# Two 64x128 tensor engine tiles in place of four 64x64 tiles, in the second block matmul of a two-layer AFNO kernel

## The chip, the cores and the metric

The kernel runs on one core of a Trainium2 chip. The metric is the device time of one execution in microseconds (us), from its first to its last instruction and what lies around that. Three executions took 1629.14, 1629.23 and 1629.48 us; their median is 1629.23 us. A difference of about 0.2% (3.3 us) is what a measurement of this kernel can tell from none.

## What is computed

Two layers, one after the other, on x of shape (2, 128, 128, 128) (image, height, width, channel), all in fp32. Each layer is an AFNO block (a filter in the Fourier domain) followed by an MLP:

```
h  = layer_norm(x, n1_g, n1_b)
xf = rfft2(h, axes=(1, 2), norm='ortho')      # 128 x 65 frequencies, complex
xf -> (.., 8 blocks, 16 channels)
o1r = relu(xr @ w1[0] - xi @ w1[1] + b1[0])   # per block, 16x16 weights
o1i = relu(xi @ w1[0] + xr @ w1[1] + b1[1])
o2r = o1r @ w2[0] - o1i @ w2[1] + b2[0]       # per block, 16x16 weights
o2i = o1i @ w2[0] + o1r @ w2[1] + b2[1]
y   = irfft2(softshrink(o2r) + 1j * softshrink(o2i)) + h
h   = y + x
out = gelu(layer_norm(h) @ mw1 + mb1) @ mw2 + mb2 + h
```

The change touches the computation of o2r and o2i alone.

## The kernel before, in words

The work is four steps (layer 0 on image 0, layer 0 on image 1, then layer 1 on both). Each step has five stages on TensorE, in this order: `dft_w` (L581, transform along the width), `filter_` (the transform along the height and the block matmuls), `idft_h` (L724), and `mlp`, which holds the last inverse transform (L743 to L749), the transposes (L757), the first MLP product (L763 to L765) and the second (L797). Everything is written out by hand: the order of a queue is the order of the code, and engines hand work to each other by semaphores that count.

`filter_` goes through 17 pairs of spectra. A pair p is two spectra, q = 0 and 1, each of four frequencies of the width (pair 1 has one frequency). For each pair:

- `dft_h` (L591, TensorE): 4 matmuls for each q, 128x128 tiles, transform along the height, into PSUM banks 0 and 1.
- ACT copies them to `gsb` (L871).
- `mix1` (L611, TensorE): 16 matmuls on tiles of 64x64 (pairs 0 and 1 also use tiles of 32x64), the first block matmul, into banks 2 and 3.
- ACT applies bias and relu (L878) into `osb`: 128 partitions (two groups g of 64), for each q and frequency i the 128 positions k of the height.
- `mix2` (L649, TensorE): the second block matmul. `osb` is the stationary operand (what is loaded into the array), `w2s` (64 partitions x 64) the moving one. The output goes to bank 4 + 2(p mod 2) + g: partitions are the positions k, columns the real and imaginary channels.
- DVE adds the bias (L1119), clips (L1121), subtracts (L1134 or L1125): the softshrink. The result goes to `arena`, which `idft_h` reads.

The order on TensorE inside the stage is, after a start, `mix1(p+1)`, `mix2(p)`, `dft_h` for pair p+3, and so on; after pair 4 there are two more matmuls (`edges`, L688). The waits of `mix2(p)` are: the DVE must have read what pair p-2 left in the banks (`v_out`), and ACT must have written `osb` of this q (`o_out`). Its last matmul signals `m2_mm` for both q; ACT's relu of pair p+1 and DVE's L1119 of pair p wait for it.

A logical fp32 matmul is two weight loads (LDWEIGHTS) and two matmul instructions (MATMUL) in the trace. So a `mix2` of four frequencies, 32 logical matmuls, has 64 of each in the profile.

Of the kernel before, what the change touches and what calls it, by code (L numbers as in the profile page):

```python
# [45 lines left out]
HALF = C // 2  # L46
# [9 lines left out]
GROUP = 4  # L56
# [97 lines left out]
def afno(nc, x, consts, params, out):  # L154
    ctx = ExitStack()
    with ctx:
        top = [(nc.sbuf_base + 63) // 64 * 64]

        def at(name, shape, offset, dtype=F32):
            return nc.alloc_sbuf_tensor_at(name, shape, dtype, offset=offset)  # L160

        def size(shape):
            return int(np.prod(shape[1:])) * 4

        def sb(name, shape, dtype=F32):
            offset = top[0]
            top[0] = (offset + size(shape) + 31) // 32 * 32
            return at(name, shape, offset, dtype)
# [43 lines left out]
        w2s = sb("w2s", [P, 2, 2, QUART])  # L212
# [24 lines left out]
        osb = at("osb", [P, 2, GROUP, P], o); o += size(osb.shape)  # L237
# [29 lines left out]
        ps = ctx.enter_context(nc.psum_tensor("ps", [P, 8, 512], F32))  # L267
# [271 lines left out]
        def _(pe):  # L539
# [96 lines left out]
            def mix2(s, p):  # L636
                kws = 1 if p == 1 else GROUP
                if s == 0 and p == 1:
                    pe.wait_ge(r_dve, R_DVE)
                if p >= 2:  # L640
                    pe.wait_ge(v_out, UNITS * s + 2 * p - 2)
                for q in range(2):
                    pe.wait_ge(o_out, UNITS * s + 2 * p + q + 1)
                    for i in range(kws):
                        at_ = GROUP * HALF * q + HALF * i
                        for c in range(2):
                            for g in range(2):
                                own_rows, k = slice(HALF * g, HALF * (g + 1)), slice(HALF * c, HALF * (c + 1))
                                mm = pe.matmul(ps[k, 4 + 2 * (p % 2) + g, at_:at_ + HALF], osb[own_rows, q, i, k],  # L649
                                               w2s[own_rows, q].rearrange("p r c -> p (r c)"), start=True, stop=True)  # L650
                mm.then_inc(m2_mm, 2)

            def filter_(s):
                for cg in (CGROUPS // 2 - 2, CGROUPS // 2 - 1):
                    evicted(s, cg)
                pe.wait_ge(x_out, X_CREDIT + TILES * s - (s > 0))
                dft_h(s, 0)
                for cg in (CGROUPS - 2, CGROUPS - 1):
                    evicted(s, cg)
                dft_h(s, 1)  # L660
                pe.wait_ge(spec_done, 1 + s // IMAGES)
                mix1(s, 0)
                for q in range(2):
                    dft_h(s, 4 + q)
                for p in range(PAIRED):
                    if p + 1 < PAIRED:
                        mix1(s, p + 1)
                    if p == EDGE_PAIR + 1:
                        pe.wait_ge(y_done, (UNITS + 1) * s + 2 * EDGE_PAIR + 2)
                    mix2(s, p)  # L670
                    if p == EDGE_PAIR:
                        edges(s)
                    if p + 3 < PAIRED:
                        for q in range(2):
                            dft_h(s, 2 * p + 6 + q)
                if s:
                    fc1_held(s, 0)
                    fc1_held(s, 1)
                else:
                    pe.wait_ge(v_out, UNITS * s + UNITS - 2)  # L680
                    keep_warm(8, 6)
# [895 lines left out]
```

## Time and profile before

| | |
|---|---|
| median of three executions | 1629.23 us |
| the profiled execution | 1629.48 us |
| its span | 1627.7 us |
| PE (matmul) busy | 1556.1 us, 96% |
| PEld (weight load) busy | 1379.1 us, 85% |
| DVE busy | 990.3 us, 61% |
| ACT busy | 889.3 us, 55% |
| POOL busy | 620.4 us, 38% |
| L649 (`mix2`) MATMUL | x4160, 73.3 us busy |

The busy time of a group is the time in which at least one of its instructions ran; TensorE's instructions overlap, so the mean duration of one times the count is far more than the busy time. The chain of waits (the chain of work that ended last) gives each piece of time to one instruction only, and so it is the better place to see what a block costs.

### The profile page before, as it was taken

To read this page: it belongs to the slowest core of one execution; us is meant where nothing else is said; L and a number is where in the kernel's file an instruction comes from. 1 tells how busy PE (TensorE), PEld (TensorE's weight loads), DVE (VectorE), ACT (ScalarE), POOL (GpSimd) and SP (SyncE) were. 2 spreads that over 40 slices of the span, in tenths; PEclk is the share of its full clock that TensorE was granted. 3 is DMA by queue.
4 is the path that set the end of the run, shared out by engine and by line. 5 is a ranking of instruction groups with operands and counts; after the bars stand their busy time and mean duration, and the time that the engine had idled before them with its cause. 6 is when DMAs were issued, how large, how long until landed. Compare 5 with 4: busy or idle time off the path is not lost.

```text
span 1627.7 us, 43919 instructions
## 1 busy us (share of the span) xinstructions
PE 1556.1 (96%) x16132; PEld 1379.1 (85%) x16132; DVE 990.3 (61%) x2433; ACT 889.3 (55%) x1638; POOL 620.4 (38%) x782
## 2 busy tenths in 40 slices
PE   0999999999999899999999989999999989999999
PEld 0987888888998788888898888888889879888888
DVE  7967556656537665665655766565663675555553
ACT  5544366666534356666643436666662443666665
POOL 5800046776800017677660003667673000111111
PEclk9999999999999999999999999999999999999999
DMA  8410713333300062333420052333331006011111
GB/s 225 172 45 3 241 49 107 104 99 119 98 15 3 9 240 86 108 101 99 124 79 2 3 203 66 104 110 97 104 111 46 3 3 207 27 39 32 32 39 46
DMA packets 168583, 138.30 MB, mean 85 GB/s; under 512 B 10882, under 2 KB 132484, under 8 KB 168452
## 3 DMA queue, kind: packets, MB, share of 16 engines
q1 hardware_dynamic: 167268, 136.24, 26.6%
q8 instruction: 96, 1.57, 0.4%
q10 hardware_dynamic: 1184, 0.20, 0.1%
q14 instruction: 35, 0.29, 0.1%
HBM read 69.30 MB, written 67.11 MB: 84 GB/s over the span
## 4 chain that ended last, share of the span: by engine, by line
PE 93%; DVE 3%; ACT 1%; SPq 1%; DMA 1%; issue 1%; POOL 0%; ACTq 0%; DVEq 0%
PE ps L797 27%; PE ps L591 8%; PE ps L611 8%; PE ps L581 7%; PE ps L763 7%; PE ps L765 7%; PE ps L724 7%; PE ps L764 7%; PE ps L757 3%; PE ps L649 3%; PE ps L743 3%; PE ps L749 3%; SPq L431 1%; DMA first<-in_x_dram 1%; PE ps L779 1%
## 5 line engine op out<-in xcount | busy, mean ns | idle before, releaser
L797 PEld LDWEIGHTS ps<-mw,gel 128*128 128x128 f32 x4000 | 520.6, 191 | 42.3
L797 PE MATMUL ps<-mw,gel 128*128 128x128 f32 x4000 | 523.7, 274 | 0.0
L907 ACT ACTIVATE gel<-ps,mb1f 128x512 f32<-128x512 f32 x500 | 343.7, 687 | 250.6 <-PE ps L765 219.7
L1473 POOL TENSOR_TENSOR arena<-arena,mb2rep 128x512 f32<-128x512 f32 x125 | 160.2, 1282 | 634.5 <-ACT hn L893 634.5
L763 PE MATMUL ps<-hth,mw1h 128*128 128x512 f32 x512 | 259.7, 507 | 4.5 <-DVE vsb L1119 1.7
L1462 POOL TENSOR_SCALAR arena<-xnext,rstd,shift 128x128 f32<-128x128 f32 x360 | 159.4, 462 | 207.6 <-DVE shift L1356 207.6
L893 ACT ACTIVATE hn<-arena,shift,rstd 128x128 f32 (+1 forms) x512 | 221.6, 483 | 16.8 <-DVE shift L1356 16.8
L765 PE MATMUL ps<-hth,mw1l 128*128 128x512 f32 x512 | 202.1, 395 | 0.0
L764 PE MATMUL ps<-htl,mw1h 128*128 128x512 f32 x512 | 200.8, 392 | 0.0
L1203 DVE TENSOR_TENSOR arena<-ps,arena 128x512 f32 (+1 forms) x60 | 41.5, 691 | 252.0 <-PE ps L749 233.4
L871 ACT COPY gsb<-ps 128x512 f32<-128x512 f32 x128 | 69.1, 589 | 159.1 <-PE ps L611 153.0
L1220 DVE TENSOR_TENSOR htl<-ps,hth 128x512 fp32r<-128x512 f32 x128 | 88.2, 689 | 97.5 <-ACT hth L901 97.5
L1119 DVE TENSOR_TENSOR vsb<-ps,b2cols 128x512 f32<-128x512 f32 (+1 forms) x136 | 90.3, 664 | 88.2 <-PE ps L649 88.2
L611 PE MATMUL ps<-gsb,w1s 64*64 64x252 f32 (+5 forms) x2304 | 128.0, 359 | 9.2 <-ACT osb L878 6.2
L591 PE MATMUL ps<-cst,arena 128*128 128x128 f32 x1024 | 131.3, 281 | 2.3 <-ACT gsb L871 2.0
L1420 POOL TENSOR_TENSOR gz<-arena,gain 128x512 f32<-128x512 f32 x96 | 123.8, 1290 | 7.0
L591 PEld LDWEIGHTS ps<-cst,arena 128*128 128x128 f32 x1024 | 119.8, 191 | 6.9 <-ACT gsb L871 2.5
L581 PE MATMUL ps<-cst,arena 128*128 128x128 f32 x1024 | 121.4, 282 | 0.9 <-POOL arena L1433 0.9
L581 PEld LDWEIGHTS ps<-cst,arena 128*128 128x128 f32 x1024 | 120.9, 196 | 1.0 <-DVE arena L1085 1.0
L724 PEld LDWEIGHTS ps<-cst,arena 128*128 128x128 f32 x1024 | 115.3, 192 | 7.2 <-DVE arena L1134 6.2
L724 PE MATMUL ps<-cst,arena 128*128 128x128 f32 x1024 | 116.0, 275 | 4.7 <-DVE arena L1134 4.7
L901 ACT CAST hth<-ps 128x512 fp32r<-128x512 f32 x128 | 75.2, 587 | 80.1 <-PE ps L757 80.1
(111 smaller groups left out, 2125.6 us busy)
## 6 DMA issues: line engine op xcount, KB each, us to landing
arena<-aside SPq DMA_DIRECT2D x128, 256.0 KB, 4.8
aside<-gz SPq DMA_DIRECT2D x96, 256.0 KB, 3.0
between<-xout SPq DMA_DIRECT2D x62, 256.0 KB, 2.3
out_dram<-xout SPq DMA_DIRECT2D x62, 256.0 KB, 2.3
xnext<-between SPq DMA_DIRECT2D x60, 256.0 KB, 3.0
aside<-first SPq DMA_DIRECT2D x32, 256.0 KB, 2.3
xnext<-in_x_dram SPq DMA_DIRECT2D x30, 256.0 KB, 3.1
first<-in_x_dram SPq DMA_DIRECT2D x1, 960.0 KB, 7.4
```

The costliest lines, as they stand in the source:

```text
L581: mm = pe.matmul(ps[:, 2 + cg % 4, P * i:P * i + P], rows_of(s)[:, (GROUP * cg + i) // 2, :, i % 2], FW, start=True, stop=True)
L591: mm = pe.matmul(ps[:, q, P * i:P * i + P], spec_of(s)[:, GROUP * b + i, q].rearrange("p g r c -> p (g r c)"), FH, start=True, stop=True)
L611: mm = pe.matmul(to[:, :, dst[0]:dst[1]], w1s[own_rows, kind, q].rearrange("p r c -> p (r c)"), gsb[own_rows, q, j0:j1, src[0]:src[1]], st ...
L724: mm = pe.matmul(ps[:, cg % 4, P * i:P * i + P], y_of(s)[:, q, ch, :], IH, start=True, stop=True)
L763: pe.matmul(bank, h, hth[:, r % 2, :], start=True, stop=False)
L764: pe.matmul(bank, h, htl[:, r % 2, :], start=False, stop=False)
L765: pe.matmul(bank, l, hth[:, r % 2, :], start=False, stop=True).then_inc(f1_mm, 1)
L797: mm = pe.matmul(ps[:, r % 2, P * i:P * i + P], gel[:, r % 2, m, P * i:P * i + P], mw2[:, s // IMAGES, m, :], start=(m == 0 and i == 0), s ...
L893: ins = act.activation(hn[:, r % 2, i, :], row, ACT.Identity, bias=shift[:, r // 2, r % 2 * ROWS + i:r % 2 * ROWS + i + 1], scale=rstd[:, ...
L907: act.activation(gel[:, r % 2, m, :], ps[:, 2 + m % 2], ACT.Gelu, bias=mb1f[:, s // IMAGES, m:m + 1]).then_inc(gelu_out, 1)
L1462: ins = pool.tensor_scalar(zrow(s + 1, h0 + k), pairs(xnext[:, r, k, :]), rstd[:, r // 2, row:row + 1], shift[:, r // 2, row:row + 1], ALU ...
L1473: pool.tensor_tensor(t, t, b, ALU.add).then_inc(mb2_done, 1)
```

## The change

`mix2` gives up its split of the stationary operand into two halves of 64 columns (c = 0, 1). Each matmul now loads 64 partitions x 128 columns of `osb` and writes all 128 partitions of its bank. The two groups g stay two matmuls, one on the array's upper 64 rows and one on its lower 64. The offset `at_` is written in another way and has the same value (256 q + 64 i). The number of logical matmuls of four frequencies goes from 32 to 16, over the kernel from 2080 to 1040, and of instructions in the trace from 4160 to 2080 of each kind. Operands, banks, waits and signals are the same, and so is every other engine's code.

```diff
                     for i in range(kws):
-                        at_ = GROUP * HALF * q + HALF * i
-                        for c in range(2):
-                            for g in range(2):
-                                own_rows, k = slice(HALF * g, HALF * (g + 1)), slice(HALF * c, HALF * (c + 1))
-                                mm = pe.matmul(ps[k, 4 + 2 * (p % 2) + g, at_:at_ + HALF], osb[own_rows, q, i, k],
-                                               w2s[own_rows, q].rearrange("p r c -> p (r c)"), start=True, stop=True)
+                        for g in range(2):
+                            own_rows = slice(HALF * g, HALF * (g + 1))
+                            at_ = 2 * HALF * 2 * q + HALF * i
+                            mm = pe.matmul(ps[:, 4 + 2 * (p % 2) + g, at_:at_ + HALF], osb[own_rows, q, i, :],
+                                           w2s[own_rows, q].rearrange("p r c -> p (r c)"), start=True, stop=True)
```

TensorE's queue before, at the start of `filter_` in the first step: `mix1(1)` (L611), `mix2(0)` (L649), `dft_h` (L591), `mix1(2)`, `mix2(1)`. The shape is the output's.

```order
12 L611 MATMUL ps<-gsb,w1s 64x65 x4
13 L611 MATMUL ps<-gsb,w1s 64x63 x12
14 L649 MATMUL ps<-w2s,osb 64x64 x32
15 L591 MATMUL ps<-cst,arena_51 128x128 x8
16 L611 MATMUL ps<-gsb,w1s 64x4x65 x4
17 L611 MATMUL ps<-gsb,w1s 64x4x63 x12
18 L649 MATMUL ps<-w2s,osb 64x64 x8
```

The same place now, where the line of `mix2` is L648:

```order
12 L611 MATMUL ps<-gsb,w1s 64x65 x4
13 L611 MATMUL ps<-gsb,w1s 64x63 x12
14 L648 MATMUL ps<-w2s,osb 128x64 x16
15 L591 MATMUL ps<-cst,arena_51 128x128 x8
16 L611 MATMUL ps<-gsb,w1s 64x4x65 x4
17 L611 MATMUL ps<-gsb,w1s 64x4x63 x12
18 L648 MATMUL ps<-w2s,osb 128x64 x4
```

Nothing moved: each block of `mix2` stands where it stood, with half as many matmuls of twice the output partitions.

## Rows read from the trace of the kernel before

**Rows 1.** The page: busy time, and TensorE's granted clock.
```profile
PE 1556.1 (96%) x16132; PEld 1379.1 (85%) x16132; DVE 990.3 (61%) x2433; ACT 889.3 (55%) x1638; POOL 620.4 (38%) x782
...
PEclk9999999999999999999999999999999999999999
```
**Rows 2.** The page: chain of waits, share by engine.
```profile
PE 93%; DVE 3%; ACT 1%; SPq 1%; DMA 1%; issue 1%; POOL 0%; ACTq 0%; DVEq 0%
```
**Rows 3.** Chain, steady filter, step 0, then step 1: start us, us, what.
```profile
95.22 1.98 PE ps L591 x16
97.20 1.87 PE ps L611 x32
99.07 0.93 PE ps L649 x64
...
498.31 1.06 PE ps L688 x4
499.37 1.78 PE ps L591 x16
```
**Rows 4.** Timeline of PE around 492.4 us, three windows: start, duration, what.
```profile
492.42 0.24 PE L649 MATMUL ps<-w2s,osb 64*64 64x64 f32 x4
...
492.42 0.29 PE L649 MATMUL ps<-w2s,osb 64*64 64x64 f32 x8
...
492.42 1.11 PE L649 MATMUL ps<-w2s,osb 64*64 64x64 f32 x64
```
**Rows 5.** Groups by line and form, weight loads: count, busy us, mean ns.
```profile
L591 PEld LDWEIGHTS ps<-cst,arena 128*128 128x128 f32 x1024 | 119.8, 191 | 6.9 <-ACT gsb L871 2.5 <-issue 0.8
...
L649 PEld LDWEIGHTS ps<-w2s,osb 64*64 64x64 f32 x4160 | 73.2, 135 | 11.5 <-DVE vsb L1119 4.3
...
L611 PEld LDWEIGHTS ps<-gsb,w1s 32*64 32x64 f32 x256 | 4.4, 132 | 1.6 <-issue 1.1
```
**Rows 6.** Timeline at 195 us, L734: full-width weights, one moving column.
```profile
194.98 0.95 PE L734 MATMUL ps<-columns,mw1raw 128*128 128x1 f32 x8
...
194.87 0.97 PEld L734 LDWEIGHTS ps<-columns,mw1raw 128*128 128x128 f32 x8
```
**Rows 7.** Chain, longest pieces: full-width tiles with 128 moving columns.
```profile
46.30 30.39 PE ps L581 x256
...
163.55 23.49 PE ps L724 x208
```
**Rows 8.** Chain, step 1, the filter's first pairs.
```profile
477.61 0.62 PE ps L611 x32
478.23 1.09 PE ps L649 x64
...
481.30 1.92 PE ps L611 x32
...
483.25 0.59 ACT gsb L871
```
**Rows 9.** Timeline, step 1, dft_h after mix2(1).
```profile
483.88 2.05 PE L591 MATMUL ps<-cst,arena 128*128 128x128 f32 x16 [0.47 <-ACT gsb L871]
```
**Rows 10.** Timeline, step 1, the filter's last pairs and idft_h.
```profile
550.32 1.14 PE L649 MATMUL ps<-w2s,osb 64*64 64x64 f32 x64
551.53 0.69 DVE L1119 TENSOR_TENSOR vsb<-ps,b2cols 128x512 f32<-128x512 f32 x1 [0.53 <-PE ps L649]
...
552.26 0.43 DVE L1121 TENSOR_SCALAR csb<-vsb 128x512 f32<-128x512 f32 x1
...
552.42 1.18 PE L649 MATMUL ps<-w2s,osb 64*64 64x64 f32 x64 [0.96 <-ACT osb L878]
552.72 0.69 DVE L1134 TENSOR_TENSOR arena<-vsb,csb 128x512 f32<-128x512 f32 x1
...
555.11 0.68 DVE L1119 TENSOR_TENSOR vsb<-ps,b2cols 128x512 f32<-128x512 f32 x1
...
557.04 3.17 PE L724 MATMUL ps<-cst,arena 128*128 128x128 f32 x26 [1.26 <-DVE arena L1134]
```

## The prediction, made before the changed kernel ran

> **What bounds the kernel now.** I read the page first. TensorE is busy 96% of the span and its clock is granted in full in all 40 slices, the 2.4 GHz level [rows 1]. The chain of waits lies on PE for 93% [rows 2]. So a microsecond of PE inside the filter is very likely a microsecond of the kernel, and the question is which of the blocks of `mix2` lie on that chain.
>
> Next the chain in the steady part of the filter. The reader is to see a pattern without a hole: L591 1.98 us, L611 1.87 us, L649 0.93 us, then L591 again [rows 3]. That is one pair in 4.78 us, all PE. No other engine appears, so here a longer or shorter L649 moves all that follows one for one.
>
> Then the two ends of the stage, where other engines do appear. At the start, `mix2(0)` (1.09 us, x64) is followed on the chain by L591 and, at 481.30, by L611 without a wait; but the next `dft_h` comes after an ACT copy, not after `mix2(1)` [rows 8], and PE had idled 0.47 us for it [rows 9]. So `mix2(1)`, the short one, has 0.47 us to spare. At the end, `mix2(15)` (550.32) releases DVE at 551.53, where DVE had idled 0.53 us; DVE then works without a pause through four rounds of softshrink until `idft_h` starts at 557.04 [rows 10]. `mix2(16)` (552.42, 1.18 us) ends at 553.60 and its reader on DVE starts at 555.11: 1.5 us to spare [rows 10]. So of 17 blocks a step, 15 full ones lie on the path (pairs 0 and 2 to 15): 60 in the kernel. The blocks of pairs 1 and 16 are covered.
>
> **The change, part by part.** What a block does now: 64 matmuls in 0.93 us [rows 3], 14.5 ns each on average. How they come shows what limits them. Four matmuls take 0.24 us together though one takes 0.22 by itself (their spread is some 20 ns, 7 ns from one start to the next), eight take 0.29 us [rows 4]: the fifth starts only about 55 ns after the first. So four tiles run side by side, and a round of four takes (1.11 - 0.24) / 15 = 58 ns [rows 4]; 16 rounds are 0.93 us. The round is not limited by issue (the four starts lie within 20 ns, then nothing starts for nearly 40) but by what each tile does: 64 moving columns, and a weight load of 64 columns.
>
> The change keeps the moving columns at 64 for each matmul, has two tiles in place of four, and so keeps the number of rounds: 32 instructions over 2 tiles, 16 rounds. What doubles is the width of each weight load, 64 to 128 columns.
>
> What does a load of 128 columns cost? L734 shows it alone: 128-column weights with one moving column, so that the matmul is next to nothing. Eight loads take 0.97 us and one lasts 0.19, so they follow each other every (0.97 - 0.19) / 7 = 111 ns [rows 6]. L724, with the same weights and 128 moving columns, has one matmul every 23.49 / 208 = 113 ns [rows 7]: load and matmul of one tile do overlap, and the longer of the two sets the pace. A 64-column load fits into the 58 ns round of today. The duration of one load says the same: 191 ns for 128 columns, 135 for 64, and 132 for 64 columns on only 32 rows [rows 5]. 64 more columns are 56 ns more, and half the rows are nothing less. So I expect a load of 64 rows and 128 columns to take what a full one takes.
>
> The two groups g, on different rows, load side by side today: with four tiles in one round of 58 ns, two of them share their columns, and two loads of 56 ns in a row would not fit. I assume that this holds for the wider tile. Then a round is 111.5 ns, a block 16 x 111.5 = 1.78 us, and it costs 1.78 - 0.93 = 0.85 us more. Sixty blocks: 51.1 us.
>
> **The switch of tile shape.** L591 takes 1.98 us after the 64x64 tiles of L649, but 1.78 us after L688, which has full-width tiles too [rows 3]: going from 64x64 to 128x128 costs 0.20 us. `mix2(0)`, which comes after `mix1(1)` with its 32x64 tiles, takes 1.09 us where the others take 0.93 [rows 3, 8]: a change of the row size alone costs 0.16 us. Until now L611 and L649 had one shape, 64x64; now there is a border between them, new in pairs 2 to 15 (in pair 0 there was one before, pair 16 comes after no `mix1`): 14 a step, 56 in all. No row shows the border from 64x64 to 64x128. Bounds: from nothing to 0.20 us, and since the border behind `mix2` changes as well, down to 0.20 us less than now for each of 60 blocks, if leaving 64x128 for 128x128 were free. I take the nearest row, 0.16 us, and the leaving as today: 56 x 0.16 = 9.0 us.
>
> The Trainium skill has a rule here that speaks against this change: "TensorEngine Tiling (Array Packing)", section "Key Properties", says that a change of the tiling mode, not of the tile alone, drains the engine. The 1.98 against 1.78 us of L591 agrees with it; by that rule the new border costs something, and the border behind `mix2` stays what it is.
>
> **What else moves.** Nothing on ACT, DVE, POOL or the queues is touched. Behind a longer `mix2(p)` wait DVE's L1119 and ACT's relu of pair p+1, which wait for its last matmul. ACT's relu then has the 1.98 us of L591 as before, and DVE, which needs about 3.6 us for a pair (two times 0.69, 0.43 and 0.69 us [rows 10]), gets a longer period: no new wait. Pair 1 grows by 4 rounds x 53 ns + 0.16 = 0.37 us, below its 0.47 us of cover; pair 16 by 0.85, below 1.5. Both cost nothing; without the cover they would cost (0.37 + 0.85) x 4 = 4.9 us. The clock stays full, as PE gets busier and not idler.
>
> Sum: 51.1 + 9.0 = 60.1 us. On the profiled execution, 1629.5 us (a span of 1627.7 and 1.8 around it), that is 1689.6; it lies 0.3 us above the median of the runs, so the forecast is 1689 us. The steady pair goes from 4.78 to 5.79 us.
>
> Its own range: with no cost at the new border 1680; with leaving free as well, 1668. Upwards, 0.20 at the border adds 2.2 us, and a pace like that of L581, 30.39 / 256 = 118.7 ns [rows 7], adds 60 x 16 x 7.2 ns = 6.9: 1699. I put 1668 to 1702.
>
> **The rivals.**
>
> *The load does not matter, the round stays at 58 ns.* If a load takes its time by the number of weights (64x128 is half of 128x128), not by columns, the block stays at 0.93 us and only the borders cost: 1629 to 1638 us. For it: no row shows a 64x128 load. Against: 32x64 and 64x64 loads last the same [rows 5].
>
> *Faster: the instructions are what limits.* If the 14.5 ns for an instruction is a fixed price of issuing a load and a matmul, half as many need 32 x 14.5 = 0.46 us, 0.47 less; 60 blocks are 28 us, so 1601, or 1610 with the new borders. It decides from the point where a round of two takes less than 58 - 0.16 / 16 = 48 ns. For it: the mean per instruction is small enough to be such a price. Against: the starts inside a round are 7 ns apart [rows 4], so issue can go twice as fast.
> "TensorE: Matmul & The Clock Gate" of the Trainium skill, section "Wait — 56ns, not 53.3ns?", gives a floor of about 25 ns from one matmul's start to the next, however small they are. By that floor halving the count would help, an estimate of 64 x 25 = 1.6 us down to 0.8; the trace does not agree, as 64 take 0.93 us.
>
> *The two row halves do not load side by side at this width.* Then 32 loads follow each other: 32 x 111.5 = 3.57 us, 2.64 more. 60 x 2.64 + 9 = 167, and pairs 1 and 16 come out of their cover (0.3 and 1.1 us a step, some 6 in all): 1802 us. For it: today each half of the columns may have a path of its own, and one wide tile would share it. Against: the two rows of one half do overlap today.
>
> *Load and matmul of a tile no longer overlap.* The round is then 111.5 + 53 = 165 ns, the block 2.63 us: 60 x 1.70 + 9 = 111, 1741 us. Against: they overlap in L724 and in today's L649.
>
> **How the numbers follow.** The forecast's case 0.80, the round stays 0.07 (0.03 of it within 0.2%, 0.04 above), faster 0.04, no side-by-side 0.05, no overlap 0.04. A measurement of this kernel tells about 0.2% from no change, 3.3 us. So faster 0.04, same 0.03, slower 0.93. The likeliest case's own range leaves 0.2 outside, so it is the range: 1668 to 1702 us.
>
> **What would show it.** In the profile after: L648 with x2080 of each kind; a mean load of about 191 ns in place of 135; in the chain 1.8 to 1.95 us for L648 x32, and L591 still 1.98; in the timeline, two matmuls close together, and the next two some 111 ns later. DVE's idle time ahead of L1119 grows by nearly what the kernel does. Wrong would be: a round of 58 ns (the first two rivals), of 165 or of 223 (the last two), L591 below 1.98 (leaving got cheaper), or the growth of pairs 1 and 16 appearing on the chain.

## The result: 4.1% slower, with the profile after

The changed kernel takes 1696.67 us (median of four, 1692.47 to 1697.93) against 1629.36 of the kernel before (now four executions, 1629.14 to 1630.52). The ratio is 1.0407, 95% interval 1.0387 to 1.0426. The forecast was 1689 us with a range of 1668 to 1702.

| | before | after |
|---|---|---|
| profiled execution, its span | 1629.48, 1627.7 us | 1697.23, 1695.4 us |
| mean granted clock over the span | 1.000 | 0.991 |
| `mix2` MATMUL | x4160, 73.3 us busy | x2080, 135.3 us busy |
| one steady pair on the chain | 4.78 us | 5.78 us |

The page of the kernel after, its lines for the busy time, the clock and the chain, and the two groups of `mix2`, whose line is now L648; they answer to [rows 1, 2, 5]:

```profile
PE 1632.8 (96%) x14052; PEld 1439.7 (85%) x14052; DVE 989.6 (58%) x2433; ACT 893.5 (53%) x1638; POOL 618.5 (36%) x782
...
PEclk9999999999999899999999999999999999999999
...
PE 95%; DVE 1%; ACT 1%; SPq 1%; DMA 1%; issue 0%; POOL 0%; ACTq 0%; DVEq 0%
...
L648 PEld LDWEIGHTS ps<-w2s,osb 64*128 64x128 f32 x2080 | 125.8, 193 | 27.6 <-issue 23.1
...
L648 PE MATMUL ps<-w2s,osb 64*128 64x64 f32 x2080 | 135.3, 281 | 3.8 <-ACT osb L877 3.8
```

2080 instructions fewer of each kind, and PE is busy for 77 us more. A load on 64 rows and 128 columns lasts 193 ns, nearly what a full one takes (191 in [rows 5]), where one of 64 columns takes 135. One digit of the clock fell from 9 to 8.

The chain of waits of the kernel after in the steady part of step 1 (start us, us, what), to be read beside [rows 3]:

```profile
507.96 0.78 PE ps L591 x7
508.75 1.87 PE ps L611 x32
510.62 1.93 PE ps L648 x32
512.55 1.98 PE ps L591 x16
514.53 1.87 PE ps L611 x32
516.41 1.93 PE ps L648 x32
518.34 1.06 PE ps L687 x4
```

L591 and L611 are what they were. `mix2` grew from 0.93 to 1.93 us, and the pair from 4.78 to 5.78. There is still no other engine in the pattern. Inside the block the matmuls now start in twos, 7 ns apart, and the next two start 105 to 112 ns later.

### The profile page after: what moved, and what is told of

Its sections match the earlier page's. It is cut to its first block, busy times and chain, and to the rows that moved or that the text cites. A ratio compares the mean times of both kernels' runs of the same rounds, so it can differ in the third digit from the quotient of the medians.

```text
span 1695.4 us, 39759 instructions
## 1 busy us (share of the span) xinstructions
PE 1632.8 (96%) x14052; PEld 1439.7 (85%) x14052; DVE 989.6 (58%) x2433; ACT 893.5 (53%) x1638; POOL 618.5 (36%) x782
## 4 chain that ended last, share of the span: by engine, by line
PE 95%; DVE 1%; ACT 1%; SPq 1%; DMA 1%; issue 0%; POOL 0%; ACTq 0%; DVEq 0%
PE ps L796 26%; PE ps L648 8%; PE ps L591 7%; PE ps L611 7%; PE ps L581 7%; PE ps L762 7%; PE ps L764 7%; PE ps L723 7%; PE ps L763 7%; PE ps L756 3%; PE ps L742 3%; PE ps L748 3%; SPq L431 1%; DMA first<-in_x_dram 1%; PE ps L778 1%; DVE pst L1069 0%
## 5 line engine op out<-in xcount | busy, mean ns | idle before, releaser
L762 PE MATMUL ps<-hth,mw1h 128*128 128x512 f32 x512 | 261.4, 511 | 2.8 <-DVE htl L1219 1.5
L764 PE MATMUL ps<-hth,mw1l 128*128 128x512 f32 x512 | 203.5, 397 | 0.0
L1118 DVE TENSOR_TENSOR vsb<-ps,b2cols 128x512 f32<-128x512 f32 (+1 forms) x136 | 90.2, 663 | 150.4 <-PE ps L648 150.4
L648 PEld LDWEIGHTS ps<-w2s,osb 64*128 64x128 f32 x2080 | 125.8, 193 | 27.6 <-issue 23.1
L1219 DVE TENSOR_TENSOR htl<-ps,hth 128x512 fp32r<-128x512 f32 x128 | 88.1, 689 | 97.6 <-ACT hth L900 97.6
L648 PE MATMUL ps<-w2s,osb 64*128 64x64 f32 x2080 | 135.3, 281 | 3.8 <-ACT osb L877 3.8
L611 PE MATMUL ps<-gsb,w1s 64*64 64x252 f32 (+5 forms) x2304 | 129.3, 362 | 9.0 <-ACT osb L877 5.9
L591 PE MATMUL ps<-cst,arena 128*128 128x128 f32 x1024 | 131.3, 281 | 0.8 <-ACT gsb L870 0.2
L591 PEld LDWEIGHTS ps<-cst,arena 128*128 128x128 f32 x1024 | 119.8, 191 | 5.5 <-ACT gsb L870 1.1
L877 ACT ACTIVATE osb<-ps,vectors 128x512 f32<-128x512 f32 (+1 forms) x136 | 83.5, 666 | 76.7 <-PE ps L648 65.2
L581 PE MATMUL ps<-cst,arena 128*128 128x128 f32 x1024 | 121.4, 282 | 1.3 <-POOL arena L1432 1.3
L581 PEld LDWEIGHTS ps<-cst,arena 128*128 128x128 f32 x1024 | 120.9, 196 | 1.4 <-DVE arena L1084 1.4
```

The source lines that it names most:

```text
L581: mm = pe.matmul(ps[:, 2 + cg % 4, P * i:P * i + P], rows_of(s)[:, (GROUP * cg + i) // 2, :, i % 2], FW, start=True, stop=True)
L591: mm = pe.matmul(ps[:, q, P * i:P * i + P], spec_of(s)[:, GROUP * b + i, q].rearrange("p g r c -> p (g r c)"), FH, start=True, stop=True)
L611: mm = pe.matmul(to[:, :, dst[0]:dst[1]], w1s[own_rows, kind, q].rearrange("p r c -> p (r c)"), gsb[own_rows, q, j0:j1, src[0]:src[1]], st ...
L648: mm = pe.matmul(ps[:, 4 + 2 * (p % 2) + g, at_:at_ + HALF], osb[own_rows, q, i, :], w2s[own_rows, q].rearrange("p r c -> p (r c)"), start ...
L762: pe.matmul(bank, h, hth[:, r % 2, :], start=True, stop=False)
L764: pe.matmul(bank, l, hth[:, r % 2, :], start=False, stop=True).then_inc(f1_mm, 1)
```

## The experiments

### Half the instructions, narrow tiles

The kernel before, with one of the two column halves left out from pair 4 on:

```diff
-                        for c in range(2):
+                        for c in range(2 if p < 4 else 1):
                             for g in range(2):
```

> The kernel before with only c = 0 from pair 4 on: half the matmuls of mix2 are left out there (positions 64 to 127 stay as an earlier pair left them), tiles stay 64x64, so 32 instructions of each kind on two tiles instead of 64 on four. It has the count of the changed kernel with the narrow load. Theory (the round sets the pace, whatever the number of tiles in it): 16 rounds of 58 ns, the block stays at 0.93 us, the kernel at 1629. Rival (a price per instruction of 14.5 ns): the block falls to 0.47 us, 48 x 0.47 = 22 us, 1607.

Measured: 1628.97 us (ten runs), ratio 0.9996 (0.9987 to 1.0006). The chain of this kernel, one pair:

```profile
507.28 0.93 PE ps L649 x32
508.21 1.98 PE ps L591 x16
510.20 1.87 PE ps L611 x32
```

32 instructions take the 0.93 us that 64 took [rows 3]. Here the time of the block goes by the number of rounds, 16 in both kernels, and not by the number of instructions. The rival on the faster side falls with this: it was the only one that could have made the change a gain.

### A quarter of the moving columns

The changed kernel, with 16 moving columns in place of 64 from pair 4 on, the loads as they are:

```diff
+                    n = HALF if p < 4 else HALF // 4
...
-                            mm = pe.matmul(ps[:, 4 + 2 * (p % 2) + g, at_:at_ + HALF], osb[own_rows, q, i, :],
-                                           w2s[own_rows, q].rearrange("p r c -> p (r c)"), start=True, stop=True)
+                            mm = pe.matmul(ps[:, 4 + 2 * (p % 2) + g, at_:at_ + n], osb[own_rows, q, i, :],
+                                           w2s[own_rows, q].rearrange("p r c -> p (r c)")[:, 0:n], start=True, stop=True)
```

> The changed kernel with 16 moving columns in place of 64 in each matmul of mix2 from pair 4 on (three quarters of the second block product are left out there; DVE reads what an earlier pair left). Loads as before. Theory (the load of 128 columns sets the round): the round stays 111 ns, the block 1.93 us, the kernel at 1690 to 1700 us apart from the clock. Rival (the load is hidden and the moving side or the sum of both sets it): 48 columns x 2 passes at 2.4 GHz are 40 ns less in each of 16 rounds, 0.64 us less in 48 blocks on the path, 31 us: 1666 us.

Measured: 1700.12 us (two runs), with a mean granted clock of 0.988. The timeline around the block of pair 4, the first with 16 columns, then two pieces of the chain: a block of pair 2, which still has 64 columns, and one of a later pair, which has 16:

```profile
520.84 1.86 PEld L649 LDWEIGHTS ps<-w2s,osb 64*128 64x128 f32 x32 [0.38 <-issue]
520.84 1.96 PE L649 MATMUL ps<-w2s,osb 64*128 64x16 f32 x32
```
```profile
509.34 1.93 PE ps L649 x32
...
533.27 1.89 PE ps L649 x32
535.16 1.98 PE ps L591 x16
```

With the form 64x16 the block takes 1.89 us in place of 1.93. Three quarters of the moving columns are gone and 0.04 us of a block is won, where the rival expected 0.64: the weight load sets the round. The kernel as a whole is not faster than the changed one; its mean clock is lower, 0.988 against 0.991.

### The row halves in turn

The changed kernel with the two loops exchanged:

```diff
-                    for i in range(kws):
-                        for g in range(2):
+                    for g in range(2):
+                        for i in range(kws):
```

> The changed kernel with the loop over g outside the loop over i: the four matmuls of one row half come one after the other, then the four of the other. Same instructions, same results. Theory (loads of the two row halves run side by side, and the queue does not look far ahead): now most loads follow one another on one tile, so a block of mix2 goes from 1.93 us towards 32 x 111.5 ns = 3.6 us, and the kernel from 1697 towards 1795 us. Rival (the halves never ran side by side, or the queue finds the other half by itself): block and time unchanged, 1697.

Measured: 1744.64 us (two runs), ratio 1.0702 (1.0681 to 1.0724). The chain:

```profile
507.97 2.53 PE ps L648 x32
510.50 1.98 PE ps L591 x16
...
518.99 2.53 PE ps L648 x32
```

The block goes from 1.93 to 2.53 us, 0.60 more by order alone. So the two row halves do load side by side when they alternate, and an order that puts the four matmuls (eight loads in the trace) of the same half in a row loses a part of it. But only a part: all in turn would be 3.57 us, and 3.7 with the border. Neither theory had this right. In the block at 518.92 us the loads start at 0, 108, 217, 329 and 441 ns, one by one, and then at 501, 552, 609 and 664 ns, two in each 111 ns. The likely reading is that TensorE works ahead with the other half while it is still busy with the first; the records don't say which half a load is for, so that is argued and not shown.

Of the 48 us over the changed kernel, 60 x 0.60 = 36 are the blocks. Most of the remaining 12 goes with the clock, whose mean was 0.986. From the end of `dft_w` to the start of `idft_h` the first three steps take 115.0 to 116.5 us, with 14 to 17 us at the lower level there and just behind. The fourth has 3.4 us at it and takes 111.2. That is 9.5 us more than the 101.7 of the kernel with both holes filled (below), in which that stage keeps its full clock, and 15 blocks of 0.60 are 9.0.

### What a border costs

Two kernels that differ in order alone. Both do one q of every block with wide tiles and the other with 64x64 tiles:

```diff
                     pe.wait_ge(o_out, UNITS * s + 2 * p + q + 1)
+                    if q == 1:
+                        for i in range(kws):
+                            for g in range(2):
...
+                    else:
+                        for i in range(kws):
...
+                            for c in range(2):
```

and the same with `q == 0`. With q = 1 wide the tiles go 64x64 (L611), 64x64, 64x128, 128x128. With q = 0 wide they go 64x64 (L611), 64x128, 64x64, 128x128: one border more.

> The kernel before with the changed mix2 for q = 1 only: each block is 32 instructions on 64x64 tiles, then 16 on 64x128 tiles. Theory (111.5 ns against 58 a round, and 0.15 us for the border from 64x64 to 64x128, which now lies inside the block): block 8 x 58 + 8 x 111.5 ns + 0.15 = 1.51 us, 0.58 more than before, 60 x 0.58 = 35 us: about 1664 us, more if the clock dips. Rival (the border from 64x64 to 64x128 costs nothing and the changed block was slow for another reason): block 1.36 us, 1655.

> The same with the changed mix2 for q = 0 only: 16 instructions on 64x128 tiles, then 32 on 64x64. The same instructions as in the kernel with q = 1 wide, and one border more (64x64 to 64x128 ahead of the block, 64x128 to 64x64 inside it). Theory (each border costs about 0.15 us): 0.15 us a block more than with q = 1 wide, 60 x 0.15 = 9 us: about 1673 us. Rival (borders between tiles of 64 rows cost nothing, only those to 128 rows do): the same time as with q = 1 wide.

Measured: 1668.14 us (two runs) and 1672.72 us (two runs). The chain with q = 1 wide (L657 is the 64x64 body, L649 the wide one):

```profile
520.40 0.46 PE ps L657 x32
520.87 1.04 PE ps L649 x16
521.90 1.98 PE ps L591 x16
```

and with q = 0 wide:

```profile
521.79 1.04 PE ps L649 x16
522.83 0.62 PE ps L657 x32
523.46 1.98 PE ps L591 x16
```

1.50 against 1.66 us for the same instructions: the extra border is 0.16 us. It is paid by the instructions that stand behind it: the same 32 narrow ones take 0.46 us behind tiles of their own shape and 0.62 behind wider ones. The border is extra in pairs 2 to 15 alone, as in pair 0 both kernels come from the 32x64 tiles of `mix1(1)`. The medians lie only 4.6 us apart, not 56 x 0.16 = 9.0, and the granted clock goes with that: 0.995 in the profiled run with q = 1 wide, 1.000 with q = 0 wide. In step 0, where both have the full clock all through the filter, the stage takes 95.3 and 97.6 us from the end of `dft_w` to the start of `idft_h`: 2.3 more, which is 14 x 0.16.

### The clock at the end of the filter

The changed kernel takes 7 us more than the 60 that blocks and borders explain. The trace shows a lower clock in it at the end of the filter in each step. The kernel after from 569 to 593 us, at the end of the filter of step 1, in stretches (length, busy us and count of PE, PEld, DVE, ACT, POOL, granted clock, DMA share, GB/s):

```profile
575.90:579.30 3.40, 1.88 (x34) 1.70 (x36) 2.00 (x4) 1.65 (x3) 0.00 (x0) 0.97 0.00 0
579.30:582.70 3.40, 3.40 (x37) 2.26 (x31) 1.53 (x3) 0.00 (x0) 0.00 (x0) 0.53 0.00 0
582.70:586.10 3.40, 2.46 (x44) 2.35 (x42) 1.88 (x4) 1.26 (x2) 0.00 (x0) 0.97 0.03 5
586.10:592.90 6.80, 6.80 (x36) 6.10 (x35) 5.17 (x9) 1.59 (x3) 0.00 (x0) 0.51 0.00 1
```

Before each fall PE had a hole: 1.52 us before `mix1(16)`, 0.94 us before `mix2(16)`. In the other three steps the clock falls once, behind the second hole. The kernel before has these holes too (1.54 us, and 0.96 in [rows 10]) and its clock stays up. What PE did in the low stretches shows in the chain of the kernel after:

```profile
578.60 3.26 PE ps L611 x32
581.86 2.27 PE ps L648 x32
...
584.21 0.70 ACT osb L877
584.90 0.14 issue
585.04 2.94 PE ps L648 x32
587.98 0.72 PE ps L762
...
590.84 9.21 PE ps L723 x74
```

`mix1(16)` takes 3.26 us here and 1.94 in the steps where its clock is up. `mix2(16)` takes 2.94. It stands on the chain, and `idft_h` (L723) follows the first MLP product (L762 to L764) without a hole, where before PE idled 1.26 us for DVE [rows 10]. In all four steps of the profiled run `mix2(16)` is on the chain and no hole is left ahead of `idft_h`: with the low clock the block of pair 16 has come out of its cover.

The test fills the holes with matmuls that nobody reads:

```diff
+                if p == PAIRED - 1:
+                    keep_warm(6, 0)
                 if p:
                     pe.wait_ge(o_out, UNITS * s + 2 * p)
...
                 if p >= 2:
                     pe.wait_ge(v_out, UNITS * s + 2 * p - 2)
+                if p == PAIRED - 1:
+                    keep_warm(3, 0)
```

> The changed kernel with matmuls whose result nobody reads in TensorE's two holes at the end of the filter: 12 instructions before mix1(16) (hole of 1.5 us) and 6 before mix2(16) (hole of 0.94 us), each shorter than its hole. Theory (the 7 to 8 us that the changed kernel takes beyond the 60 of longer blocks and borders are the four stretches at the clock's lower level, which follow holes at the end of the filter; with the holes filled the clock stays up): clock 1.000, 1689 to 1690 us. Rival (the clock falls because of the wide blocks themselves, or the extra time is not the clock's): 1697 us or a little more.

Measured: 1689.4 us (four runs, 1689.23 to 1690.47), ratio 1.0363 (1.0346 to 1.038), clock 0.999. The chain of this kernel over the same place (L808 are the fillers, L613 is `mix1`, L652 is `mix2`, L1122 DVE's first instruction of a softshrink):

```profile
575.39 1.93 PE ps L652 x32
577.32 1.53 PE ps L808 x12
578.86 1.87 PE ps L613 x32
580.73 1.96 PE ps L652 x32
...
582.71 0.70 DVE vsb L1122
...
587.47 0.70 DVE arena L1137
588.18 0.04 issue
588.22 5.85 PE ps L727 x50
```

`mix1(16)` is back at 1.87 us, `mix2(16)` is off the chain, which ends the stage on DVE as in the kernel before, and 18 matmul instructions more in each step make the kernel 7.3 us faster. 1689.4 is 59.9 us above the 1629.48 that the kernel before took on the same chip. From the end of `dft_w` to the start of `idft_h` step 1 takes 101.7 us against 86.9 before and 104.3 in the changed kernel. One low stretch of 3.4 us is left in this kernel, in step 0 behind `idft_h`.

Two more kernels fill one hole each.

> The changed kernel with only the hole of 1.5 us before mix1(16) filled (12 instructions). Theory (this longer hole, between two wide blocks, is what takes the clock down): clock back near 1.000 and 1690 us. Rival (every hole near a wide block does it, the 0.94 us before mix2(16) too): the clock still dips, 1692 to 1697.

> The changed kernel with only the hole of 0.94 us before mix2(16) filled (6 instructions). Theory (the longer hole is the cause): no gain, 1694 to 1698 us and a clock of 0.991 to 0.995. Rival: the clock stays at 1.000 and the time is 1690.

| | us | ratio, 95% interval | mean clock of the profiled run | clock at the end of the filter, step 1 (569 to 592.9 us) | the same, step 2 (979 to 1003 us) |
|---|---|---|---|---|---|
| no hole filled | 1696.67 | 1.0407 (1.0387 to 1.0426) | 0.991 | 0.79 | 0.86 |
| the first | 1692.97 (1691.13, 1694.81) | 1.0385 (1.0355 to 1.0415) | 0.993 | 0.86 | 0.86 |
| the second | 1693.33 (1693.0, 1693.66) | 1.0387 (1.0357 to 1.0418) | 0.997 | 0.93 | 0.93 |
| both | 1689.4 | 1.0363 (1.0346 to 1.038) | 0.999 | 1.00 | 1.00 |

By the medians each filler alone gives about half, but these have two runs each and their intervals reach to the rows above and below. The traces say more. With the first hole filled, the clock at the end of step 1 falls behind the second (0.50 from 585.2 to 591.9 us, after the hole before `mix2(16)`), and so in every step; with the second filled, it falls behind the first (0.50 from 579.3 to 582.6 us), in three steps of four. The theory that the longer hole is the cause, and the shorter does nothing, is wrong; both matter.

What makes the same holes harmless before and harmful after was not settled. Wide blocks around them are not enough by themselves: the kernel with q = 0 wide has holes of 1.54 and 0.96 us at the end of step 1 and keeps 1.000 over the whole run, and the one with q = 1 wide, the same instructions in another order, falls to the lower level at these holes in three steps of four.

## Why the prediction was right, and where it was off

**What bounds the kernel.** Right. In the steady filter the chain still holds only PE, and with the clock up a block's growth reached the end one for one: the filter of step 1 grew by 14.8 us in the kernel with both holes filled, and the forecast has 60.1 / 4 = 15.0.

**Which blocks count.** Right as long as the clock is up: 60 blocks, with pairs 1 and 16 under cover. The filled kernel shows it by its total, 59.9 us over 60 blocks and 56 borders, and by its chain. In the changed kernel itself one of the prediction's own signs of being wrong came true: `mix2(16)` is on the chain in all four steps. It outgrew its cover only together with the low clock, as the filled kernel shows. For pair 1 in the kernel after, the timeline shows `dft_h` still released by ACT's copy, not by `mix2(1)`:

```profile
500.13 0.66 PE L648 MATMUL ps<-w2s,osb 64*128 64x64 f32 x8
500.27 1.07 ACT L870 COPY gsb<-ps 128x512 f32<-128x512 f32 x2 [3.19 <-PE ps L611]
...
500.90 1.19 PEld L591 LDWEIGHTS ps<-cst,arena 128*128 128x128 f32 x10 [0.25 <-ACT gsb L870]
```

**The round.** Right, and by its reason. The term 1.78 - 0.93 = 0.85 us was read from a matmul with one moving column (L734) and from the durations of loads by their columns. The block measured 1.93 with its border of about 0.15 in it, which leaves 1.78. The kernel with a quarter of the moving columns (1.89 us a block) shows that the load sets the pace, and the one with half the count (0.93) that the number of instructions doesn't.

**The border.** 0.16 us was taken from the nearest row, a change of row size, and the pair of half-wide kernels gave 0.16. Leaving for 128x128 stayed at its price, L591 at 1.98. "TensorEngine Tiling (Array Packing)" of the Trainium skill, section "Key Properties", says that a change of the tiling mode drains the engine. These runs agree with it: the same 32 instructions take 0.62 us behind another shape and 0.46 behind their own.

**The clock.** This step failed: "The clock stays full, as PE gets busier and not idler." With both holes filled the kernel takes 1689.4, so the clock is nearly the whole difference between 1689 and 1696.7. PE's busy time did grow, by 77 us, and the clock fell all the same, for 7 to 10 us a step. I took the busy share for a guarantee of the clock and put no term and no rival there. That a busy row says little about how much is computed in it shows in the kernel with few moving columns: a quarter of the columns, and PE is busy for all of the 1.89 us of the block.

**The range.** That 1696.67 us lies inside 1668 to 1702 is in part luck. Above 1689 the range had 2.2 us for a dearer border and 6.9 for a slower pace of the loads, and a rest up to 1702 without a reason given. Neither of the two came; the clock used their room.

**The rivals.** The rival of an unchanged round, the one of a price per instruction, the one of row halves that don't overlap and the one of load and matmul in sequence (a 2.63 us block) are each contradicted by a block of 1.93 us. The third has a true core that I had not seen: side by side depends on the order of the queue. The sign on DVE came too: its idle time ahead of the softshrink's first instruction (L1119, now L1118) went from 88.2 to 150.4 us.

## What to carry to other kernels

Count rounds, not instructions, where small tiles run side by side. In this kernel a round cost the longer of its moving columns and its weight load: `mix1` and the narrow `mix2` load the same 64 columns, and a round of `mix1` with about 256 moving columns takes 1.87 / 8 = 0.23 us against 0.058 with 64; the wide `mix2` takes 111 ns a round with 64 moving columns and with 16. The load went by columns and hardly by rows: 135 and 132 ns for 64 columns on 64 and 32 rows, 191 and 193 ns for 128 columns on 128 and 64 rows. So the stationary operand split into halves that load side by side (0.93 us a block) was better here than the wide one (1.78 us without its border), as few columns move. Neighbouring blocks of one tile shape saved 0.16 us at each border, and matmuls on different rows did best when they alternated in the queue. After an edit that lengthens weight loads, look at the granted clock around the holes that are there already; where it fell, filling them helped here.

## What the runs showed of the hardware that was not expected

- With the same holes on PE (1.5 and 0.9 us), the clock stays at 1.000 in the kernel with narrow blocks and falls to its lower level, 1.2 GHz, for some 7 to 10 us a step in the one with wide blocks. Filling the holes brought back 7.3 us. With half of each block wide the clock fell in one order of the instructions (0.995) and not in the other (1.000).
- A queue of four matmuls on the upper rows followed by four on the lower still overlaps in part: 2.53 us for a block that would be some 3.7 in sequence and is 1.93 when they alternate.
- The order of the same instructions moved the time by 0.16 us a block, with one change of tile shape more.
